# Cross-attention and mixture-of-experts block: the first expert's gate, the block loads, the layout's place and the last rows rearranged

**Profiler page.** The page is one execution under the profiler, slowest core; times in us unless marked ns, Lnnn a source line. Parts: engine busy times, 40 slices in busy tenths (PEclk is TensorE's granted clock), DMA queues, the critical chain, the costliest instruction groups (busy, mean ns, idle before and its releaser), DMA issues. The chain is left out here.

```text
span 1422.8 us, 22033 instructions
## 1 busy us (share of the span) xinstructions
PE 1345.3 (95%) x6791; PEld 1124.1 (79%) x6791; DVE 1005.2 (71%) x2539; ACT 819.7 (58%) x2259; POOL 286.2 (20%) x380
## 2 busy tenths in 40 slices
PE   6899998999999999999999989999999997999995
PEld 4677777888787888888888878788877885777773
DVE  5687756888888877878878877344434334999994
ACT  4565545766666676676776755222222113888994
POOL 2343342111111111111111110000001110233432
PEclk9999999999999999999999999899999998999998
DMA  6756644557323332333323343443444226774331
GB/s 204 233 156 188 194 141 122 159 161 205 92 72 88 93 100 83 97 88 93 100 68 91 100 118 108 161 152 119 136 147 150 90 97 238 232 224 108 76 74 30
DMA packets 245663, 184.60 MB, mean 130 GB/s; under 512 B 110904, under 2 KB 207788, under 8 KB 245547
## 3 DMA queue, kind: packets, MB, share of 16 engines
q1 hardware_dynamic: 232234, 155.80, 37.3%
q0 software_dynamic: 5824, 12.97, 3.9%
q10 hardware_dynamic: 7488, 14.43, 3.0%
HBM read 118.65 MB, written 66.35 MB: 130 GB/s over the span
## 5 line engine op out<-in xcount | busy, mean ns | idle before, releaser
L1226 ACT ACTIVATE probs<-probs,small 112x375 f32<-112x375 f32 x256 | 155.8, 609 | 111.6 <-DVE small L1402 107.8
L413 DVE TENSOR_TENSOR chunk_lo<-expert_sb,chunk_hi 128x512 fp32r<-128x512 f32 x252 | 160.0, 687 | 17.2 <-ACT chunk_hi L408 16.9
L408 ACT CAST chunk_hi<-expert_sb 128x512 fp32r x252 | 146.0, 620 | 29.2 <-PE o_ps L294 10.4
L1397 DVE CUSTOM_DVE_ANT_0 probs<-score_ps,mask_sb 112x375 f32<-112x375 f32 x256 | 139.4, 545 | 18.8 <-PE score_ps L294 17.7
L1095 POOL TENSOR_SCALAR small<-small 125x4 f32<-125x4 f32 x48 | 9.3, 193 | 475.7 <-ACT k_squares L1167 475.5
L1410 DVE TENSOR_SCALAR probs<-probs,small 112x375 f32<-112x375 f32 x256 | 94.7, 413 | 4.6
L292 PE MATMUL score_ps<-kT_hi,qT_hi 128*112 128x376 f32 x256 | 87.9, 343 | 9.1 <-DVE small L1397 7.3
L1167 ACT ACTIVATE k_squares<-k_sb 125x128 bf16<-125x128 f32 x192 | 57.1, 298 | 64.3 <-DVE k_sb L1337 64.3
L293 PE MATMUL score_ps<-kT_lo,qT_hi 128*112 128x376 f32 x256 | 85.4, 334 | 0.0
L294 PE MATMUL score_ps<-kT_hi,qT_lo 128*112 128x376 f32 x256 | 85.2, 333 | 0.0
L1257 ACT CAST pT_hi<-pT_ps 125x448 fp32r<-125x448 f32 x128 | 61.9, 533 | 39.5 <-PE pT_ps L1602 39.4
(11 more groups left out here) (238 smaller groups left out, 3879.9 us busy)
## 6 DMA issues: line engine op xcount, KB each, us to landing
q_hi<-qo_hi SPq DMA_DIRECT2D x56, 256.0 KB, 2.3
q_lo<-qo_lo SPq DMA_DIRECT2D x56, 256.0 KB, 2.8
qT_hi<-q_hi SPq DMA_DIRECT2D x64, 224.0 KB, 3.4
qT_lo<-q_lo SPq DMA_DIRECT2D x64, 224.0 KB, 3.6
attended<-o_sb SPq DMA_DIRECT2D x64, 224.0 KB, 2.4
at_raw<-attended SPq DMA_DIRECT2D x14, 1024.0 KB, 5.5
ctx_raw<-ctxT SPq DMA_DIRECT2D x16, 750.0 KB, 4.8
xs_rows<-zeros SPq DMA_DIRECT2D x4, 1344.0 KB, 7.4
```

What stands on the lines that cost most here:

```text
L408: nc.scalar.copy(chunk_part[k % RING][0][:], chunk_of(held, k)).then_inc(chunk_hi, 1)
L413: nc.vector.tensor_tensor(chunk_part[k % RING][1][:], chunk_of(held, k), chunk_part[k % RING][0][:].bitcast(F32), ALU.subtract).then_inc(c ...
L1226: nc.scalar.activation(probs[s % 2][0:S, h, :], probs[s % 2][0:S, h, :], ACT.Exp, bias=neg_top[:, h:h + 1], accum_out=total[:, h:h + 1]).t ...
L1397: nc.vector.tensor_tensor_reduce(probs[s % 2][0:S, h, :], score_ps[h % 2][0:S, 0:SE], mask_sb[:], 1.0, LOWEST, ALU.add, ALU.max, top[:, h: ...
```

**Timings so far.**

| what | us |
|---|---|
| median of 3 runs (1424.8 to 1430.09) | 1425.44 |
| the profiled execution, its own time | 1424.52 |
| its span in the trace | 1422.8 |
| TensorE busy | 1345.3 (95%) |
| VectorE busy | 1005.2 (71%) |
| ScalarE busy | 819.7 (58%) |
| GpSimd busy | 286.2 (20%) |
| TensorE busy from 1080 to 1186 us (106 us of the all-token stage), granted clock 1.00 | 105.12 |
| TensorE busy from 1186 to 1205 us (19 us, entry to the expert stage), granted clock 0.73 | 12.63 |
| TensorE busy from 1400 to 1423 us (23 us, the end), granted clock 0.73 | 5.32 |
| distance of two 128x512 products in a steady all-token tile (1130.68 to 1130.91) | 0.23 |
| one steady all-token tile (turn of h at 1135.57 and at 1144.81) | 9.24 |
| TensorE's wait for hT_f before h of tile 0 is turned (1046.35) | 0.77 |

**Task.**

```python
x = x + xattn(layernorm(x), ctx_2048, mask, ...)     # Wq, Wk, Wv, Wo, RMS norms, softmax
x = x + ffn(layernorm(x), ...)

def ffn(hidden_states, router_w, gate_w, up_w, down_w, shared_gate_w, shared_up_w, shared_down_w):
    x = hidden_states.reshape(-1, 512)               # 1792 rows
    logits = x @ router_w                            # 8 experts, one for each row
    expert_idx = jnp.argmax(logits, axis=-1)
    score = jax.nn.sigmoid(jnp.max(logits, axis=-1))
    xs = x * score[:, None]
    out = jnp.zeros_like(x)
    for e in range(8):
        m = (expert_idx == e)[:, None]
        xe = jnp.where(m, xs, 0.0)
        h = jax.nn.silu(xe @ gate_w[e]) * (xe @ up_w[e])
        out = out + jnp.where(m, h @ down_w[e], 0.0)
    shared = jax.nn.silu(x @ shared_gate_w) * (x @ shared_up_w) @ shared_down_w
    return out + shared
```

**Modification.**

- The gate of the first block's owner is loaded by its number (read from owner_i) behind the load of h of tile 5 into first_raw, and split in tile 8 into four pairs of buffers of its own (first_part), from which TensorE reads the first block's gate.
- Scaling and scattering of rows run one tile ahead (tiles 2 and 3 in step 2). SyncE loads blocks 0 and 1 in front of the last two x2 stores, TensorE turns block 0 in front of the last shared down product.
- In tile 1 h of tile 2 is turned and split in front of the layout and of the shared down product of tile 0. In the last projection tile, h is turned three heads later.
- Expert 2 is loaded in tile 2 instead of tile 12. The experts behind it wait for the first gate's products (the last held one also for the x2 stores).
- For the last two blocks, x2 is gathered plainly into the buffer that becomes their output (y_out of the one, block_in for the other), VectorE adds o_ps to it, and GpSimd scatters it. The last down weights are split in front of the emT copy.
- The biases of q are loaded in two halves instead of four quarters, the first behind the second piece of wq. Some semaphores are merged, and the places of some buffers swapped so that they are free in time.

Left out below: buffer places, merged semaphores and their waits.

```diff
@@ -39,7 +39,8 @@
 WO_AT = 5
-EARLY_AT = (0, 1, NT - 2)
+EARLY_AT = (0, 1, 2)
+FIRST_LOAD, FIRST_SPLIT = 5, 8
 ROW = H + 16
...
@@ -191,7 +192,9 @@
         h_later = [sb(f"h_in{i}", [128, H], F32, b_phase) for i in (2, 3)]
-        sb("before_shared", [128, 4 * NH * 128 - 2 * H], F32, b_phase)
+        first_raw = sb("first_raw", [128, KC, F], F32, b_phase)
+        first_part = [[sb(f"first_{n}{c}", [128, F], F32R, b_phase) for n in ("hi", "lo")] for c in range(KC)]
+        sb("before_shared", [128, 4 * NH * 128 - 2 * H - 3 * KC * F], F32, b_phase)
         gate_raw, gate_lo = raw_and_low("gate", PIECE, b_phase)
...
@@ -400,11 +403,14 @@
 
+        def parts_of(j, k):
+            return first_part[k] if j == 0 and k < KC else chunk_part[k % RING]
+
         def chunk_high(act, j, held, chunks):
...
                 before = chunks_through(j, k) - RING
-                if not isinstance(before, int) or before > 0:
-                    wait_apart(act, act_passed, chunk_used, before)
+                if j > 0:
+                    wait_apart(act, passed, chunk_used, before)
                 nc.scalar.copy(chunk_part[k % RING][0][:], chunk_of(held, k)).then_inc(chunk_hi, 1)
...
@@ -442,6 +448,11 @@
 
+            def load_first():
+                sp.wait_ge(owners, 1)
+                first = sp.value_load(owner_i[0:1, 0:1], min_val=0, max_val=E - 1)
+                sp.dma_start(first_raw[:], expert_w[0][bass.ds(first, 1)].rearrange("a (c p) n -> p (a c) n", p=128)).then_inc(first_loaded, 16)
+
             def store_x2(i):
...
@@ -455,29 +466,33 @@
                 load_h(i, i % 2, i == 0, i == NT - 1)
-            for i in range(NT - 2, NT):
-                store_x2(i)
+                if i == FIRST_LOAD:
+                    load_first()
             for p in range(2):
...
             load_block(sp, 1, 1)
+            for i in range(NT - 2, NT):
+                store_x2(i)
 
...
                 sp.sem_inc(downs_held, 1)
-            sp.wait_ge(x2_stored, 16 * NT)
             sp.wait_ge(shared_out, NT)
+            sp.wait_ge(chunk_used, KC)
             for e in range(EARLY, E):
+                if e == HELD - 1:
+                    sp.wait_ge(x2_stored, 16 * NT)
                 if e == HELD:
                     slots = sp.value_load(count_i[0:1, 1, 0:1], min_val=0, max_val=NT)
-                    wait_apart(sp, sp_passed, chunk_lo, 3 * KC * slots - KC + LO_FROM)
+                    wait_apart(sp, passed, chunk_lo, 3 * KC * slots - KC + LO_FROM)
                 for n in range(2):
...
                 if e == HELD:
-                    wait_apart(sp, sp_passed, chunk_lo, 3 * KC * slots + 2 * KC + LO_FROM)
+                    wait_apart(sp, passed, chunk_lo, 3 * KC * slots + 2 * KC + LO_FROM)
                 load_expert(sp, e, [2])
...
@@ -486,6 +501,8 @@
                 eng.dma_start(expert_sb[:, held_at(e), n], expert_w[n][e].rearrange("(c p) n -> p c n", p=128)).then_inc(expert_loaded[e], 16)
+
+        last_base = {SLOTS - 2: y_out[(SLOTS - 2) % 2], SLOTS - 1: block_in[(SLOTS - 2) % 2]}
 
...
@@ -510,6 +527,21 @@
                                         ALU.mult, ALU.add).then_inc(token_made, 1)
+
+            def base_rows(j):
+                pool.wait_ge(token_made, j + 1)
+                if j == SLOTS - 1:
+                    pool.wait_ge(e_turned, SLOTS - 1)
+                else:
+                    pool.wait_ge(y_stored, 16 * (j - 1))
+                nc.gpsimd.indirect_dma_start(out=last_base[j][:, 0:H], out_offset=None, in_=x2_dram[:, :],
+                                             in_offset=bass.IndirectOffsetOnAxis(ap=token_i[:, j:j + 1], axis=0)).then_inc(base_loaded[j % 2], 16)
+
+            def store_rows(j, rows_out):
+                nc.gpsimd.indirect_dma_start(out=out.rearrange("b s h -> (b s) h"),
+                                             out_offset=bass.IndirectOffsetOnAxis(ap=token_i[:, j:j + 1], axis=0),
+                                             in_=rows_out[:, 0:H], in_offset=None,
+                                             bounds_check=TOK - 1, oob_is_err=False).then_inc(y_stored, 16)
 
...
@@ -518,18 +550,19 @@
                 pool.wait_ge(y_based, 16 * (j + 1))
-                nc.gpsimd.indirect_dma_start(out=out.rearrange("b s h -> (b s) h"),
-                                             out_offset=bass.IndirectOffsetOnAxis(ap=token_i[:, j:j + 1], axis=0),
-                                             in_=y_out[j % 2][:], in_offset=None,
-                                             bounds_check=TOK - 1, oob_is_err=False).then_inc(y_stored, 16)
-            pool.wait_ge(x2_stored, 16 * NT)
-            pool.wait_ge(none_zeroed, 16)
+                store_rows(j, y_out[j % 2])
             for j in range(SLOTS):
                 token_of_rows(j)
+                if j == 2:
+                    pool.wait_ge(x2_stored, 16 * NT)
                 if j > 2:
                     finish_rows(j - 3)
-            for j in range(SLOTS - 3, SLOTS):
-                finish_rows(j)
+            for j in last_base:
+                base_rows(j)
+            finish_rows(SLOTS - 3)
+            for j in last_base:
+                pool.wait_ge(y_made, j + 2)
+                store_rows(j, last_base[j])
 
...
@@ -572,8 +605,12 @@
                 nc.scalar.activation(gate_sb[:], score_ps[0][:], ACT.Silu).then_inc(silued, 1)
-                if isinstance(i, int) and i in EARLY_AT:
+                if i in EARLY_AT:
                     load_expert(act, EARLY_AT.index(i))
+                if i == FIRST_SPLIT:
+                    act.wait_ge(first_loaded, 16)
+                    for c in range(KC):
+                        nc.scalar.copy(first_part[c][0][:], first_raw[:, c, :]).then_inc(chunk_hi, 1)
                 if first:
...
@@ -582,12 +619,13 @@
                 act.wait_ge(mid_turned, i + 1)
+                if first:
+                    for n in range(2):
+                        act.wait_ge(h_stored[n], 8 * NT)
                 nc.scalar.copy(mT_part[0][:].rearrange("p c n -> p (c n)"), pT_ps[0][:]).then_inc(mT_hi, 1)
...
             act.sem_inc(y_made, 1)
-            act.wait_ge(owners, 1)
-            act.wait_ge(shared_out, NT)
 
...
@@ -604,21 +642,22 @@
             def out_y(j, p):
-                if isinstance(j, int) and j == SLOTS - 1:
-                    act.wait_ge(chunk_used, 3 * KC * SLOTS)
-                else:
-                    act.wait_ge(chunk_used, chunks_through(j + 1, 3 * KC - 1))
+                act.wait_ge(chunk_used, chunks_through(j + 1, 3 * KC - 1))
+                if j == 0:
+                    act.wait_ge(x2_stored, 16 * NT)
                 wait(act, y_stored, 16 * (j - 1))
...
                 load_block(act, j, p)
-            gate_high(0, place_of_slot(act, 0))
             places_now = Places(act)
...
             next_block(2, 0)
-            act.wait_ge(x2_stored, 16 * NT)
+            places_now.of(0, 0, 0)
+            owner_first = act.value_load(owner_i[0:1, 0:1], min_val=0, max_val=E - 1)
+            act.wait_ge(experts_held, owner_first + 1)
+            act.wait_ge(shared_out, NT)
 
...
@@ -633,13 +672,13 @@
                     gate_high(j + 1, held)
+                if last:
+                    down_high(SLOTS, SLOTS - 1, places_now.of(j, p, 0))
                 act.wait_ge(e_mid_turned, j + 1)
                 nc.scalar.copy(emT_part[0][:].rearrange("p c n -> p (c n)"), pT_ps[0][:]).then_inc(emT_hi, 1)
-                if not first:
+                if not first and not last:
                     out_y(j - 1, 1 - p)
             steps(act, SLOTS, block)
-            down_high(SLOTS, SLOTS - 1, place_of_slot(act, SLOTS - 1))
-            out_y(SLOTS - 1, (SLOTS - 1) % 2)
 
...
@@ -676,15 +715,21 @@
                 nc.vector.tensor_tensor(mid_sb[:], score_ps[1][:], gate_sb[:], ALU.mult).then_inc(mid_made, 1)
-                if isinstance(i, int) and i == 1:
+                if not last:
+                    hT_low(i + 1)
+                if i == FIRST_SPLIT:
+                    dve.sem_inc(chunk_lo, LO_FROM)
+                    for c in range(KC):
+                        dve.wait_ge(chunk_hi, c + 1)
+                        nc.vector.tensor_tensor(first_part[c][1][:], first_raw[:, c, :], first_part[c][0][:].bitcast(F32),
+                                                ALU.subtract).then_inc(chunk_lo, 1)
+                if i == 1:
                     lay_out(dve)
...
                     scale(1, 1)
-                if not last:
-                    hT_low(i + 1)
                 if not first:
...
@@ -694,8 +739,11 @@
                     own(dve)
-                else:
-                    scale(i, p)
+                elif i == 2:
+                    scale(2, 0)
+                    scale(3, 1)
+                elif not last:
+                    scale(i + 1, 1 - p)
 
...
@@ -703,21 +751,24 @@
                     dve.wait_ge(xs_stored[p], through(i - 2, p))
```

(87 more changed lines are left out.)

**After the run.** Change in run time: -0.45%.

| | us |
|---|---|
| the kernel before, median of 16 runs | 1425.36 (1421.41 to 1430.19) |
| the changed kernel, median of 16 runs | 1417.95 (1414.78 to 1422.85) |
| ratio, 95% interval | 0.9955 (0.9943 to 0.9967) |
| span of the profiled execution, before and after | 1422.8 and 1416.2 |

What follows compares the result with a forecast made beforehand. TensorE is busy for 95% of the span, so only its waits and slow stretches can be won: 9.8, 3.5, 0.8 and 7.4 sum to 21.5 us, one given back, 1425.4 - 20.5 = 1405 us, range 1400 to 1413.

Steps and rivals of the forecast that it cites:

- Entry to the expert stage: Behind the last shared product: TensorE's waits and slow first products go, gate and up end near 1195.1; 9.8 us saved.
- End: Last blocks: plain x2 gather and VectorE add replace two queued gather-adds, last scatter at about 1409.4; 7.4 us saved.
- Splitting h ahead of the layout: All-token stage: removes the 2.59 us wait and slow products behind it, VectorE's later ownership steps give some back; 3.5 us.
- The wait for h's turned copy before tile 0: TensorE's wait for hT_f before h is turned was to go; 0.8 us saved.
- the 1 us that was given back for collisions of expert 2's earlier load with h: Taken off the 21.5 us sum, also for the broadcast bias load at the start.
- strongest way to a slower time: Earlier loads hold up h rows, about 2 us wait in each of thirteen shared tiles, clock falls: 1434 us; slower 0.02.

**Why the prediction was right at the entry and wrong in the all-token stage.**

**Main cause.** The forecast was 1405 us, the time 1417.95. What was missing was lost in one place: two large weight transfers were issued just ahead of small transfers that TensorE needed next, the normalised rows of one tile each (h, 256 KB). The 3 MB of expert 2 went out at 1073.06 to 1074.5 and h of tile 3 at 1074.48; h landed 9.6 us later, and TensorE stood still for 8.34 us. The 1 MB of the first gate went out 0.5 us ahead of h of tile 6, which took 6.5 us, a wait of 3.18 us. Behind the long wait the products also stood 0.43 us apart instead of 0.23 for about 4 us. With expert 2 alone loaded in tile 12 again the kernel took 1406.3 us, 11.6 less. In the trace the all-token stage was 7.1 us shorter, and 3.9 us more lay ahead of it, in code that is the same. With the gate issued behind h of tile 6 and h of tile 3 ahead of the x2 store as well, no wait for h was left, the stage was 13.7 us shorter than in the changed kernel, and the kernel took 1405.8 us.

**Entry to the expert stage, forecast 9.8 us: right.** The scatters one tile earlier, blocks loaded ahead of the x2 stores and the gate split beforehand were said to remove the 4.44 and 1.40 us waits and the low clock behind them. From the silu of the last tile to that of the first block it took 23.5 us before and 13.8 after, 9.7 less, at a granted clock of 1.00 instead of 0.78. About 1 us of this came from the earlier load of expert 2, which the forecast did not count here: in the three kernels that load it in tile 12 TensorE waited 1.8 to 2.1 us for the first block, and the stretch took 14.5 to 14.9 us.

**End, forecast 7.4 us: mis-sized by 1.2.** The stretch from the last silu to the end went from 26.3 to 20.1 us, 6.2 less. The last down product was said to start 0.8 us sooner, and it started 1.06 us sooner on the span's clock, 0.65 us counted from the last silu. But from its start to the operation that reads it took 4.30 us instead of 3.00, because the last six of its twelve products ran at 0.43 us distance, the lower of the two clock levels (1.2 GHz), behind a wait of 2.50 us. The forecast took the full clock for them. Before, TensorE had waited 3.11 us at the same point and its products stayed at 0.23 us.

**Splitting h ahead of the layout, forecast 3.5 us saved: the saving came, its side effect was missed.** The 2.59 us wait went, and tile 1 took 9.4 us from silu to silu instead of 13.8. In the kernel in which nothing delays an h row the all-token stage took 119.9 us against 124.4 before, so this part is worth about 4.4 us when it is undisturbed. The changed kernel took 133.6 us there, 9.2 more than before and 13.7 more than that kernel. With the old order in tile 1 put back, the changed kernel was even 3.3 us faster (1414.7 us).

**The wait for h's turned copy before tile 0, 0.8 us: gone, but its worth is not to be seen.** No such wait is in the trace after, yet the silu of tile 0 stands at 1054.7 us against 1054.8. What lies ahead of it differed by 9.2 us between profiled executions of kernels that are the same there, so 0.8 us can't be seen.

**The step that failed is the 1 us that was given back for collisions of expert 2's earlier load with h.** In its place stood some 14 us. The forecast named the right mechanism as its strongest way to a slower time, the h rows held up by the earlier loads, but spread it as 2 us in each of thirteen tiles; the sum had 1 us for expert 2's load and nothing for the first gate's. The loss came in two tiles: waits of 8.34 and 3.18 us, with the slow products behind them 10.6 and 3.4 us. The trace before had what was needed to size it: SyncE issued h of tile 3 at 1073.94, tied to the layout of rows by expert on VectorE through the store of tile 0's result (x2) in front of it, and the silu of tile 2 came at 1077.53, 3.6 us later. The forecast itself moved tile 2 ahead by about as much (3.5 us), and h of tile 3 could not move along, since the layout in front of it now began behind the split of h. In the changed kernel the silu of tile 2 came at 1073.05, 4.5 us earlier, and the load of h of tile 3 at 1074.48, 0.5 us later: the order had turned round. Each part was looked at against the old trace, and none against the others. The same load moved in the kernel before changed nothing (1427.2 against 1425.6 us, ratio 1.0008 with an interval of 0.9995 to 1.0021), so a test of that part alone would not have shown it either. Of the 13.9 us that the two profiled spans fall short of the 20.5 forecast, the all-token stage has 11.7 (2.5 saved were forecast, 9.2 were lost), the end 1.2, and the missing 0.8 us ahead of tile 0 most of the rest.

**What stays open.** With the old order in tile 1 the changed kernel took 1414.7 us, and h of tile 4 was still 8.2 us on its way where it took 5.0 in the kernel before with the same load. Expert 2's own transfers were slower there too (15.4 against 10.2 us for the last), though for 6 us nothing else moved beside them in either kernel. And the 6.6 us that the two later fixes (the gate behind h of tile 6, h of tile 3 ahead of the x2 store) took from the all-token stage are not in the total, 1405.8 against 1406.3 us. In the profiled executions 8.1 us were lost again in other stretches, 5.8 of them ahead of tile 0 in code that is the same; whether more executions would bring the gain out was not tried.

**What to carry to other kernels.**

When a change moves a stage forward, list the transfers that hang on it and on its neighbours and put their new issue times in one row: here a 3 MB prefetch cost nothing when it went out 3.7 us behind a small urgent transfer, and 8.34 us of waiting when it slipped half a microsecond ahead of it. The next small transfer has to be in the row as well: with the prefetch 2.2 us behind h of tile 3, TensorE waited 3.36 us for h of tile 4. Issue the small transfer first in the program that issues both; with the 1 MB gate this removed the wait. Where two engines issue them, a semaphore could tie the large one to the small one; no run here tried it. Where single executions differ by more than the effect, compare distances between two events of the trace that enclose the changed stage.

**What the runs showed of the hardware.**

A small transfer beside a large one was late because its packets started late; once they had started, the DMA engines were shared nearly evenly. In the changed kernel SyncE issued an x2 store at 1074.11 and h of tile 3 at 1074.48 (queue q1), behind the 3 MB of expert 2 from ScalarE (q10). From 1076 to 1079 us nearly all packets were q10's, and q1's first one came at 1078.6:

```profile
q10 hardware_dynamic: 442, 0.88, 87.1%
q1 hardware_dynamic: 11, 0.02, 1.9%
```

The columns are packets, MB and share of the 16 engines. From 1080 to 1083 us q1 and the scatters of GpSimd (q0) had their part:

```profile
q0 software_dynamic: 148, 0.52, 42.5%
q10 hardware_dynamic: 193, 0.40, 33.9%
q1 hardware_dynamic: 178, 0.32, 27.6%
```

So q1's first packet came 4.5 us behind the issue of the x2 store, where it came 0.8 us behind it with expert 2 loaded in tile 12 (store issued at 1070.25, first packet at 1071.07). What held the start is not shown. The Trainium skill, page "DMA: Bandwidth & Descriptors", section "Issuing engines are not separate DMA queues", says that transfers started by different engines end up on the same 16 DMA engines and interleave there. By that rule the other queue is no way round a large load, and the trace agrees: h, issued from SyncE, took 9.6 us beside ScalarE's 3 MB and 2.6 us alone. The same page, section "Queues, rings and completion order", has each DMA engine go round-robin between the queues that have work for it, packet by packet. The trace agrees from 1080 to 1083 us (178 packets against 193); for the 11 against 442 ahead of that it does not tell whether q1's work had reached the engines.

TensorE's granted clock after a wait differed between executions of nearly the same code: behind a wait of 1.8 us in the second block the step from silu to silu was 9.5 us in the kernel with expert 2 loaded in tile 12 and 10.9 us with the gate moved as well, and before the last down product a wait of 2.5 us was followed by products 0.43 us apart in three of the five executions and 0.23 in the other two. Each such fall cost 1.2 to 1.8 us.
